# A layer with routed experts: the experts' blocks finish and scatter their own rows

**Trace summary.** One profiled execution on the slowest core, in us unless ns is written; L12 is line 12 of the kernel. 1 busy time (PEld: TensorE's weight loads), 2 busy tenths in 40 slices (PEclk: granted clock), 3 DMA queues, 4 the chain that ended last, 5 costly groups with the idle time before them and its releaser, 6 DMA issues. The chain is left out here.

```text
span 3529.3 us, 46714 instructions
## 1 busy us (share of the span) xinstructions
PE 3072.0 (87%) x14616; PEld 1359.4 (39%) x14617; DVE 2637.5 (75%) x4933; ACT 2030.4 (58%) x4064; POOL 1047.6 (30%) x868
## 2 busy tenths in 40 slices
PE   8958888888877798999999999999999997729993
PEld 3324444444446453223233333333332323616662
DVE  6759999999975468988889888988876754613335
ACT  6866776667741144667777777777777765202221
POOL 0019999999971043100010101100000012230003
PEclk9869999999999899999999999999999998769996
DMA  3353434443424154000110001000000003440113
GB/s 146 118 166 92 120 108 111 108 107 92 95 57 155 34 155 114 11 13 7 30 32 13 8 15 44 16 13 7 21 3 3 4 3 115 147 163 31 33 33 104
DMA packets 176449, 233.40 MB, mean 66 GB/s; under 512 B 34946, under 2 KB 112004, under 8 KB 175860
## 3 DMA queue, kind: packets, MB, share of 16 engines
q1 hardware_dynamic: 169732, 208.97, 21.1%
q0 software_dynamic: 6512, 21.89, 1.7%
HBM read 156.76 MB, written 73.66 MB: 65 GB/s over the span
## 5 line engine op out<-in xcount | busy, mean ns | idle before, releaser
L1558 ACT ACTIVATE xt<-s_p 128x512 f32<-128x512 f32 (+3 forms) x2304 | 1115.1, 582 | 483.9 <-PE s_p L1454 482.3
L1580 DVE TENSOR_REDUCE s_mx<-s_p 128x1 f32<-128x512 f32 x1792 | 1096.2, 679 | 169.8 <-PE s_p L1443 169.4
L1443 PE MATMUL s_p<-s_ks,s_qs 96*128 96x512 bf16 (+3 forms) x2304 | 822.7, 366 | 36.6 <-DVE s_mx L1580 28.4
L1454 PE MATMUL s_p<-s_qs,s_ks 99*128 99x512 bf16 (+3 forms) x2304 | 820.9, 365 | 20.4 <-ACT xt L1558 11.0
L694 PE MATMUL s_p_y<-s_hC,ident 128*128 128x512 f32 x1024 | 550.6, 656 | 127.5 <-POOL s_hC L532 127.4
L532 POOL TENSOR_TENSOR s_hC<-s_h,s_rep_c 128x2048 f32<-128x2048 f32 x128 | 579.0, 4531 | 78.3 <-DVE s_h L648 61.4
L1409 POOL TENSOR_SCALAR_AFFINE_SELECT xt<-xt 128x128 f32<-128x128 f32 x512 | 150.2, 293 | 1446.8 <-ACT xt L1558 1421.1
L1473 PE MATMUL s_p_oT<-xt,s_v 128*17 128x512 f32 (+3 forms) x4608 | 516.9, 565 | 0.0
L1443 PEld LDWEIGHTS s_p<-s_ks,s_qs 96*128 96x128 bf16 x2304 | 223.1, 97 | 528.0 <-DVE s_mx L1580 301.2
L648 DVE TENSOR_TENSOR_SCAN s_h<-s_dA,s_state,s_p_op 128x512 f32<-128x512 f32 x256 | 326.3, 1279 | 47.2 <-PE s_p_op L681 30.3
L1454 PEld LDWEIGHTS s_p<-s_qs,s_ks 99*128 99x128 bf16 x2304 | 222.2, 97 | 343.5 <-ACT xt L1558 233.7
(11 more groups left out here) (225 smaller groups left out, 2933.4 us busy)
## 6 DMA issues: line engine op xcount, KB each, us to landing
s_rep_c<-bc SPq DMA_DIRECT2D x32, 1024.0 KB, 9.2
s_rep_b<-bc SPq DMA_DIRECT2D x16, 1024.0 KB, 8.3
qk<-s_ks SPq DMA_DIRECT2D x66, 128.0 KB
sz<-s_sz SPq DMA_DIRECT2D x32, 256.0 KB, 2.4
u<-s_u SPq DMA_DIRECT2D x32, 256.0 KB, 2.4
delta<-s_delta SPq DMA_DIRECT2D x32, 256.0 KB, 2.0
s_delta<-delta SPq DMA_DIRECT2D x32, 256.0 KB, 3.0
s_u<-u SPq DMA_DIRECT2D x32, 256.0 KB, 3.5
```

Source lines behind the costliest of these rows:

```text
L1443: mm = nc.tensor.matmul(p[:, 0:w], qs[0:SR, q_slot(ph), hh * TC + i * P:hh * TC + (i + 1) * P], ks[0:SR, k_slot(G, kc), hh * TC:hh * TC + ...
L1454: nc.tensor.matmul(p_2[k % R2B][:, off:TC], ks[0:SR + 3, k_slot(G, g), hh * TC + x * P:hh * TC + (x + 1) * P], qs[0:SR + 3, q_slot(ph), hh ...
L1558: nc.scalar.activation(pt[j % RPQ][:, hh, off:TC], p_2[k % R2B][:, off:TC], ACT.Exp, scale=DH ** -0.5).then_inc(exp_ready, 1)
L1580: nc.vector.reduce_max(mx[:, ph % 2, hh * 4 + i, kc:kc + 1], p_1[n % R1B][:, 0:w], AXX).then_inc(s1_taken, 1)
```

**Starting point.**

- median of 3 runs: 3530.86 us
- profiled execution: 3531.18 us
- its span: 3529.3 us
- TensorE matmul busy: 3072.0 us (87%)
- VectorE busy: 2637.5 us (75%)
- ScalarE busy: 2030.4 us (58%)
- GpSimd busy: 1047.6 us (30%)

**Task.**

```python
x = _layernorm(x + _L0_attn_ref(x, ...))      # selective scan
x = _layernorm(x + _L0_ffn_ref(x, ...))       # adapters
x = _layernorm(x + _L1_attn_ref(x, ...))      # causal attention, 16 heads
x = _layernorm(x + _L1_ffn_ref(x, ...))       # experts:

def _L1_ffn_ref(x, centroids, ln_g, ln_b, w1, b1, w2, b2):
    aff = x @ centroids.T
    assign = jnp.argmax(aff, axis=1)
    order = jnp.argsort(assign)
    xs, es = x[order], assign[order]
    alpha = jax.nn.sigmoid(jnp.take_along_axis(aff[order], es[:, None], axis=1))
    y = jnp.zeros_like(xs)
    for e in range(8):
        h = _layernorm(xs, ln_g[e], ln_b[e])
        h = jax.nn.relu(h @ w1[e].T + b1[e])
        ye = xs + h @ w2[e].T + b2[e]
        y = y + jnp.where((es == e)[:, None], ye, 0.0)
    out_sorted = alpha * y + (1.0 - alpha) * xs
    return out_sorted[jnp.argsort(order)]
```

**Change tried.** The experts' stage is unrolled over its 39 blocks. A row of the sorted buffer grows from 256 to 516 values: the normalized input, `2 x`, alpha, the token's number and two of padding. Each block now adds, normalizes and scatters its rows to the output by token number; blank rows carry a number past the end, which the scatter skips. The stage `finish` and the second sorted buffer are gone. The blank rows are written by GpSimd at the middle quad of the attention, and the first expert weights are requested after the first two chunks' loads of `attention_out` have landed.

```diff
 # qkv_attention, GpSimd
+                pool.memset(blank[:, 0:2 * DM + 1], 0.0).then_inc(blank_set, 1)
+                pool.memset(blank[:, 2 * DM + 1:ROW], float(PAST)).then_inc(blank_set, 1)
...
                 for j in range(NQD):
+                    if j == NQD // 2:
+                        pool.wait_ge(blank_set, 2)
+                        pool.dma_start(D["sorted_in"].rearrange("(b p) n -> p b n", p=P),
+                                       blank[:].unsqueeze(1).to_broadcast([P, BLOCKS, ROW])).then_inc(blank_out, 16)
...
+                pool.wait_ge(blank_out, 16)
 # attention_out, GpSimd
-                pool.dma_start(D["sorted_in"].rearrange("(b p) n -> p b n", p=P),
-                               zeros[:].unsqueeze(1).to_broadcast([P, BLOCKS, DM])).then_inc(zero_out, 16)
+                for i in range(2):
+                    pool.wait_ge(ya_in[i], 16)
+                    pool.wait_ge(xr_in[i], 16)
                 for e in range(E1):
                     pool.dma_start(keep["w1"][:, e * KD:(e + 1) * KD, :],
...
-                    pool.tensor_tensor(xn[:, at, :], R.y[n][:], R.y[n][:], ALU.add).then_inc(kept, 1)
+                    pool.tensor_tensor(att[:, at, DM:2 * DM], R.y[n][:], R.y[n][:], ALU.add).then_inc(kept, 1)
-                    pool.tensor_copy(att[:, at, :], R2.y[n][:]).then_inc(kept2, 1)
+                    pool.tensor_copy(att[:, at, 0:DM], R2.y[n][:]).then_inc(kept2, 1)
 # route, GpSimd, ahead of the other constants
+                pool.iota(att[:, :, 2 * DM + 1], pattern=[[P, TT]], base=0, channel_multiplier=1, ...)
+                pool.memset(att[:, :, 2 * DM + 2:ROW], 0.0).then_inc(named, 1)
 # route, VectorE
-                nc.vector.reciprocal(alpha[:], ex[:]).then_inc(step, 1)
+                nc.vector.reciprocal(att[:, :, 2 * DM], ex[:]).then_inc(step, 1)
 # experts, SyncE
+                load(0)
+                load(1)
                 sp.dma_start(ln[:], D["ln"]).then_inc(vec_in, 16)
                 sp.dma_start(b1[:], D["b1"]).then_inc(vec_in, 16)
                 sp.dma_start(b2[:], D["b2"]).then_inc(vec_in, 16)
+                for i in range(2, NX):
+                    load(i)
+                for i in range(BLOCKS - NX):
+                    sp.wait_ge(sum_ready, i + 1)
+                    sp.wait_ge(x_turned, i + 1)
+                    sp.wait_ge(token_ready, i + 1)
+                    load(i + NX)
 # experts, GpSimd
+                for i in range(BLOCKS):
+                    pool.wait_ge(x_in[i % NX], 16 * (i // NX + 1))
+                    if i >= NO:
+                        pool.wait_ge(rows_out[i % NO], 16 * (i // NO))
+                    pool.tensor_copy(token[i % NO][:], xb[i % NX][:, 2 * DM + 1:2 * DM + 2]).then_inc(token_ready, 1)
+                    pool.wait_ge(rs_ready, i + 1)
+                    pool.tensor_scalar(o[i % NO], s[i % 2], mv[:, i % 2, 0:1], rs[:, i % 2:i % 2 + 1],
+                                       ALU.subtract, ALU.mult).then_inc(norm_ready, 1)
+                    pool.wait_ge(norm_ready, i + 1)
+                    pool.wait_ge(token_ready, i + 1)
+                    pool.indirect_dma_start(D["out_rows"][:], bass.IndirectOffsetOnAxis(ap=token[i % NO][:, 0:1], axis=0),
+                                            o[i % NO], None, bounds_check=L - 1, oob_is_err=False
+                                            ).then_inc(rows_out[i % NO], 16)
 # experts, ScalarE: spread(i - 1) behind the Relu of block i
+                def spread(i):
+                    act.wait_ge(mv_ready, i + 1)
+                    if i >= 2:
+                        act.wait_ge(rs_ready, i - 1)
+                    nc.scalar.activation(std[:, i % 2:i % 2 + 1], mv[:, i % 2, 1:2], ACT.Sqrt,
+                                         bias=eps[:, 0:1]).then_inc(std_ready, 1)
 # experts, VectorE: spread(i - 1) ahead of the wait for y_mm, row_sums(i) behind the sum y
+                def spread(i):
+                    dve.wait_ge(std_ready, i + 1)
+                    if i >= 2:
+                        dve.wait_ge(norm_ready, i - 1)
+                    nc.vector.reciprocal(rs[:, i % 2:i % 2 + 1], std[:, i % 2:i % 2 + 1]).then_inc(rs_ready, 1)
+
+                def row_sums(i):
+                    xi = xb[i % NX]
+                    if i >= 2:
+                        dve.wait_ge(norm_ready, i - 1)
+                    dve.wait_ge(y_ready, i + 1)
+                    nc.vector.scalar_tensor_tensor(out=s[i % 2], in0=y[i % 2], scalar=xi[:, 2 * DM:2 * DM + 1],
+                                                   in1=xi[:, DM:2 * DM], op0=ALU.mult, op1=ALU.add).then_inc(sum_ready, 1)
+                    dve.wait_ge(sum_ready, i + 1)
+                    dve.bn_stats(bst[:, i % 2, :], s[i % 2]).then_inc(stat_ready, 1)
+                    dve.wait_ge(stat_ready, i + 1)
+                    if i >= 2:
+                        dve.wait_ge(std_ready, i - 1)
+                    dve.bn_aggr(mv[:, i % 2, :], bst[:, i % 2, :]).then_inc(mv_ready, 1)
...
-def finish(nc, S, D, keep):
...
+ROW = 2 * DM + 4
+NX = 4
+NO = 3
+PAST = 2 * L
```

More of the change, by code:

```diff
@@ L1276, in qkv_attention @@
         mask1 = m.sb("s6_mask1", [P, TC])
+        blank = m.sb("s6_blank", [P, ROW])
+        blank_set, blank_out = S("blank_set"), S("blank_out")
         p_1 = [m.ps(f"s6_p_1{i}", [P, TC]) for i in range(R1B)]
@@ L1650, in attention_out @@
 def attention_out(nc, S, D, keep):
-    xn, att, aff = keep["xn"], keep["att"], keep["aff"]
+    att, aff = keep["att"], keep["aff"]
     with Mem(nc) as m:
@@ L1659, in attention_out @@
         cent = m.sb("s7_cent", [P, KD, E1])
-        zeros = m.sb("s7_zeros", [P, DM])
         ident = keep["ident"]
@@ L1672, in attention_out @@
         w_loaded = S("w_loaded")
-        zeros_ready, zero_out = S("zeros_ready"), S("zero_out")
         ya_in, xr_in = [S(f"ya_in{i}") for i in range(2)], [S(f"xr_in{i}") for i in range(2)]
@@ L1735, in _ @@
                     keep_input(NC - 2, n)
-                pool.wait_ge(zero_out, 16)
             @block.tensor
@@ L1875, in route @@
 def route(nc, S, D, keep):
-    att, aff, alpha, slot, expert_of = (keep[n] for n in ("att", "aff", "alpha", "slot", "expert_of"))
+    att, aff, slot, expert_of = (keep[n] for n in ("att", "aff", "slot", "expert_of"))
     with Mem(nc) as m:
@@ L1911, in route @@
         NCONST = 6 + E1
+        named = S("named")
         with nc.Block() as block:
@@ L1927, in _ @@
                           allow_small_or_imprecise_dtypes=True).then_inc(consts, 1)
+                pool.iota(att[:, :, 2 * DM + 1], pattern=[[P, TT]], base=0, channel_multiplier=1,
+                          allow_small_or_imprecise_dtypes=True).then_inc(named, 1)
+                pool.memset(att[:, :, 2 * DM + 2:ROW], 0.0).then_inc(named, 1)
                 pool.memset(ones[:], 1.0).then_inc(consts, 1)
@@ L1936, in _ @@
                                    pattern=[[1, P]], channel_multiplier=-1).then_inc(consts, 1)
+                pool.wait_ge(named, 2)
                 pool.wait_ge(slots_ready, 1)
@@ L2026, in experts @@
     N3 = 3
-    TURNS = BLOCKS // N3
     with Mem(nc) as m:
@@ L2031, in experts @@
         b2 = m.sb("s9_b2", [P, E1, DM])
+        eps = m.sb("s9_eps", [P, 1])
         ident = keep["ident"]
[L2034 to L2039, removed]
+        area = keep["att"][:].rearrange("p t r -> p (t r)")
+        h = [area[:, i * DF:(i + 1) * DF] for i in range(N3)]
+        hT = [area[:, (N3 + i) * DF:(N3 + i + 1) * DF].rearrange("p (k t) -> p k t", t=P) for i in range(N3)]
+        xb = [area[:, 2 * N3 * DF + i * ROW:2 * N3 * DF + (i + 1) * ROW] for i in range(NX)]
+        AT = 2 * N3 * DF + NX * ROW
+        xT = [area[:, AT + i * DM:AT + (i + 1) * DM].rearrange("p (k t) -> p k t", t=P) for i in range(N3)]
+        AT += N3 * DM
+        y = [area[:, AT + i * DM:AT + (i + 1) * DM] for i in range(2)]
+        AT += 2 * DM
+        s = [area[:, AT + i * DM:AT + (i + 1) * DM] for i in range(2)]
+        AT += 2 * DM
+        o = [area[:, AT + i * DM:AT + (i + 1) * DM] for i in range(NO)]
+        bst = m.sb("s9_bst", [P, 2, 6])
+        mv = m.sb("s9_mv", [P, 2, 2])
+        std = m.sb("s9_std", [P, 2])
+        rs = m.sb("s9_rs", [P, 2])
+        token = [m.sb(f"s9_token{i}", [P, 1], U32) for i in range(NO)]
         p_x = m.ps("s9_p_x", [P, KD, P])
@@ L2043, in experts, with expert @@
         p_y = m.ps("s9_p_y", [P, DM])
-        vec_in = S("vec_in")
-        x_in = [S(f"x_in{i}") for i in range(N3)]
-        y_out = [S(f"y_out{i}") for i in range(N3)]
+        vec_in, eps_ready = S("vec_in"), S("eps_ready")
+        x_in = [S(f"x_in{i}") for i in range(NX)]
         x_turned, xT_ready, h_mm, h_taken = S("x_turned"), S("xT_ready"), S("h_mm"), [S("h0_taken"), S("h1_taken")]
         h_turned, hT_ready = S("h_turned"), [S("hT0_ready"), S("hT1_ready")]
[L2049 to L2056, removed]
+        y_mm, y_ready, sum_ready, stat_ready, mv_ready = (
```

(230 more changed lines are left out.)

2 lines of the change are left out of this document (removed).

**Outcome.** New time over old: 0.9834, so faster.

The kernel after the change takes 3472.63 us (median of 4 runs, 3470.34 to 3474.85); the kernel before took 3530.77 us in the same comparison (4 runs, 3529.62 to 3534.15). The ratio is 0.9834, 95% interval 0.9817 to 0.9851: faster by about 58 us. The profiled executions have spans of 3529.3 us and 3471.7 us, 57.6 us apart.

What follows compares the result with a forecast made beforehand. TensorE was taken to set the pace of the experts' stage, with the final gather and layernorm alone behind it. 3530.9 - 49 (final stage) - 8 (first loads) + 3 (small costs) = 3477 us, range 3464 to 3489.

Steps and rivals of the forecast that it cites:

- The pace of the blocks: Experts' stage: VectorE's 3.4 us gap a block holds the added row work, estimated 1.5 us, so TensorE keeps its pace.
- The end of the last block: Behind the last sum: only the last block's share remains, about 7 us instead of 56.4 us; net gain 49 us.
- The stage after the attention: First loads: blank rows no longer compete; 8 us gained of 18 us waited, since the expert weights still follow.
- The small costs: Doubled rows in scatter and first loads plus two GpSimd fills cost 2 us; blank rows in mid-attention 1 us.
- The rival with the tables: Experts' blocks: square root and Relu evict each other's table, two 1.28 us loads, 100 us, total 3577 us; slower 0.02.

**Why the prediction was right, and where its steps were wrong.**

The main cause of the 58 us is that the final stage is gone and its work runs beside TensorE. From the last block's sum to the end of the span the kernel before needs 56.85 us, in which TensorE does nothing (0.00 us busy); after the change 10.2 us, a gain of 46.6 us. With everything but this fusion built into the kernel before, the total was 3515.28 us against 3527.58 us and the end still took 56.69 us, so neither of the other parts touches this share.

**The pace of the blocks: the reason held.** The step said that VectorE's gap of 3.4 us a block takes the row work and TensorE keeps its pace. It did: a block took 7.98 us after the change, while VectorE's busy time in the same 260 us went from 94 to 135 us. The row work took VectorE 1.25 us a block, where 1.5 us were estimated. Even with the row work done twice the blocks kept 7.98 us. (TensorE's busy time can't show this: it was 259.85 us of the 260 with 1085 instructions before and 259.93 us with 1110 after.)

**The pace itself: a term that the sum did not have.** TensorE got faster, by 5.1 us over the 38 steps. Before, eleven of the steps, every third one, took 8.5 us instead of 7.95 to 7.98: the turn of the loop, each about 0.55 us. Some of these 6 us are lost again, as two of the steps after the change still take 8.31 and 8.08 us. With only the loop written out the first to the last sum took 301.8 us instead of 306.6 us and the total fell by about 6 us (ratio 0.9983, 0.9971 to 0.9994). The change writes the loop out, as the diff shows, and the prediction gave that nothing. The Trainium skill, page "Runtime: NRT & Kernel Launch", section "Instruction fetch mechanics", calls control flow at run time expensive and says that kernels prefer full unrolling; this case agrees with the 0.55 us a turn. Which engine's turn costs it, and whether it is the jump or the address arithmetic in registers, no run here separates.

**The end of the last block: mis-sized.** About 7 us were given, as the sum of terms that make 6.4 us; it took 10.2 us, or 9.8 us from the end of the last sum, where the prediction began to count. From the start of that sum to the issue of the scatter 4.3 us passed instead of 3: the norm of 128 x 256 values takes 1.22 us on GpSimd, and another 0.8 us lie between its end and the issue. From that issue to the end of the span lie 5.9 us, where 1 us for the issue and 2.4 us for the landing were put.

**The stage after the attention: right in sign, wrong in reason.** The step said that the blank rows no longer compete with the first loads and gave 8 us; the stage became 5.7 us shorter, from 113.07 to 107.38 us. But taking the zeros away is not by itself what helps. With only the zeros moved into the attention the kernel was slower than before (ratio 1.0015, 1.0005 to 1.0025), the stage took 117.9 us, and TensorE's first wait was 15.64 us instead of 11.83: the zeros had stood in front of the 8 MB of weights in GpSimd's queue, and without them the weights came first. With the weights held back until the first two chunks had landed as well, the first wait was 10.0 us and the stage 108.7 us. So the gain needs the holding back of the weights, of which the prediction said only that they still follow, as its reason to count 8 us of 18: between the two kernels with the zeros moved it is worth 11 us by their medians (3532.77 and 3521.64 us). Taken out of the kernel after the change, it cost 3.9 us by the medians (3476.50 against 3472.63 us, 4 runs each). Whether it would do as much with the zeros left in their old place, no run shows.

The gain itself doesn't lie at the first wait. That wait was 9.80 us, and the stage still 112.57 us, in the kernel with only the experts' loop written out, whose stage after the attention is the one of before; so 2 us of its 11.83 us come and go without a change. It lies mainly at the third chunk: before, its load was asked for behind the zeros and the weights, and TensorE waited 6.18 us for it (5.86 us with only the loop written out); after, the load was asked for 2.8 us ahead of the weights, and TensorE didn't wait for it.

The Trainium skill, page "DMA: Bandwidth & Descriptors", section "Queues, rings and completion order", says that each transfer engine takes turns between the queues that have work for it. The traces agree, as far as they go: with the weights asked for first, the first chunk wasn't held until all 8 MB were in (the eight loads of 1 MB took 7.5 to 25.8 us to land), but it was put off from 10.0 to 15.6 us of waiting.

**The small costs: about right.** Routing, scatter and first block cost 1.9 us more where 2 us were estimated, without a row to work it out from: 0.8 us ahead of the first scatter, where the two fills are, 0.4 us over its 32 issues and 0.7 us until the first block's rows are in. In the attention, 10 MB of blank rows took 34.9 us to land, and the stretch from the first to the last store of its heads went from 1581.7 to 1582.4 us. The same stretch took 1581.1 us with only the loop written out (no blank rows in it), and 1581.0 and 1582.9 us in two other kernels with the 10 MB, so no cost can be told from chance.

**What compensated.** That the predicted gain of 54 us comes so near the 57.6 us of the traces is in part luck, for it hides five deviations: 2.4 us too much at the end and 2.3 us too much in the stage after the attention, and on the other side 5.1 us from the loop, 2.0 us in front of that stage and 1.1 us of costs that didn't come. The last 2.0 us are no effect of the change that can be told from chance: the same point came at 2970.28 us in the kernel with only the experts' loop written out, whose attention is the one of before.

**The rival with the tables.** Square root and Relu would have had to evict each other in every block; the trace has one table load of 1.28 us for the 39 blocks. The prediction gave this rival little chance for a reason that it misread in part: of the 5 loads before, one served the 16 square roots among the copies after the attention, and four fell in the final stage, where ScalarE ran the other 8 square roots alone. The Trainium skill, page "ScalarE: Activation LUTs", section "Table sets: the hidden batching unit", says that cheap functions, relu and copy among them, are in every set of tables, and the trace agrees with that one load.

**What to carry to other kernels.**

A last stage that gathers and normalizes what an earlier stage has just written is worth fusing when that earlier stage is paced by one engine and the others have gaps in each block: read the gap per block from the wait of the engine that would take the work, and count the last block's share at the end in full, issue and completion of its store included. When a transfer is taken out of a queue, look at what stood behind it: the next one moves up and can do more harm than the first. A loop of three blocks that turns in step with a saturated TensorE still shows its turn as a longer step, so look at the steps one by one and not at their mean or at TensorE's busy share. A single wait in one trace can move by 2 us with nothing changed: compare it with a second kernel that has the same stage before a gain is read from it.

**What the runs showed of the hardware that was not expected.**

- The subtraction and scaling of 128 x 256 values takes 1,223 ns on GpSimd (39 times after the change) against 416 ns on VectorE (32 times in the final stage before). In the last block, with VectorE idle, it still takes 1.22 us. Hidden in the blocks, it stands at the end of the last one.
- Scattering rows of 516 values instead of 256 costs GpSimd hardly more to issue (976 against 964 ns a transfer), though one takes 5.7 us to land instead of 2.4 us.
- A write of 10 MB in the middle of the attention, where the transfer engines are nearly idle (busy share 0.06 from 1400 to 2960 us before), costs no more than the 2 us by which the attention's length varies between kernels (1581.0 to 1582.9 us).
